# Where the attention logit of a graph layer is summed: VectorE's reduction, or copies with an accumulated sum on ScalarE

## What was changed

The sum over the features leaves VectorE's program and enters ScalarE's: for each of the 8 tiles of an octet a copy of its 64 weighted features in place, with `accum_out` for the sum. On ScalarE the attention (now with the sums ahead of it) moves behind the copy of the turned one-hots. `weigh` waits for the sums of two octets ago, as ScalarE now reads and writes its buffer.

```diff
--- before.py
+++ after.py
@@ ScalarE @@
+            def sum_logit(k):
+                d = k % 2
+                act.wait_ge(ewa_made, k + 1)
+                for t in range(OCT):
+                    last = nc.scalar.activation(ewa[d][:, t, :], ewa[d][:, t, :], ACT.Copy, accum_out=logit[d][:, t:t + 1])
+                last.then_inc(logit_made, 1)
+
             def attention(k):
                 act.wait_ge(logit_made, k + 1)
...
                     silu2(k - 3)
                 if 0 <= k - 2 < NOCT:
                     silu1(k - 2)
-                if 0 <= k - 3 < NOCT:
-                    attention(k - 3)
                 if 0 <= k - 1 < NOCT:
                     copy_turned(k - 1)
+                if 0 <= k - 3 < NOCT:
+                    sum_logit(k - 3)
+                    attention(k - 3)
@@ VectorE @@
             def weigh(k):
                 d = k % 2
                 dve.wait_ge(e2_made, k + 1)
+                if k >= 2:
+                    dve.wait_ge(logit_made, k - 1)
                 nc.vector.tensor_tensor(ewa[d][:, :, :], e2[d][:, :, :],
                                         wa[:, :].rearrange("p (t f) -> p t f", t=1).to_broadcast([P, OCT, F]),
                                         ALU.mult).then_inc(ewa_made, 1)
-
-            def sum_logit(k):
-                d = k % 2
-                dve.wait_ge(ewa_made, k + 1)
-                nc.vector.tensor_reduce(logit[d][:, :], ewa[d][:, :, :], axis=AX.X, op=ALU.add).then_inc(logit_made, 1)
...
                     weigh(k - 3)
-                    sum_logit(k - 3)
                 if k < NOCT:
                     which_node(k)
```

## The computation

```python
h = relu(layernorm(x))
radial = sum(edge_attr_3 ** 2, axis=1, keepdims=True)
edge_in = concatenate([h[row], h[col], radial], axis=1)
e = silu(edge_in @ We1 + be1)
e = silu(e @ We2 + be2)
att = sigmoid(e @ Wa + ba)          # one logit per edge: the sum that is moved
e = e * att
agg = segment_sum(e, row, num_segments=3125)
out = x + silu(concatenate([h, agg], axis=1) @ Wn1 + bn1) @ Wn2 + bn2
```

## The kernel as it stood

| | |
|---|---|
| median of the runs | 719.73 us |
| profiled execution, its own time | 720.78 us |
| its span in the trace | 719.0 us |
| busy: PE / DVE / ACT / POOL | 470.0 / 500.4 / 227.9 / 445.5 us |
| granted clock of PE, mean | 0.934 of full speed |

### Its profile

The page is one execution under the profiler, slowest core; times in us unless marked ns, Lnnn a source line. Parts: engine busy times, 40 slices in busy tenths (PEclk is TensorE's granted clock), DMA queues, the critical chain, the costliest instruction groups (busy, mean ns, idle before and its releaser), DMA issues.

```text
span 719.0 us, 19276 instructions
## 1 busy us (share of the span) xinstructions
PE 470.0 (65%) x6523; PEld 378.8 (53%) x6523; DVE 500.4 (70%) x1456; ACT 227.9 (32%) x430; POOL 445.5 (62%) x467
## 2 busy tenths in 40 slices
PE   0563365554117786768776868876777787767775
PEld 0423333322116665656665757765666666656654
DVE  5773566664014888867867688786898899878871
ACT  2221100001013434424433434343443444433332
POOL 5303567777777777777777777777777777700000
PEclk9999999999999899978998888899899999999978
DMA  5731758773243434343333244433344222031001
GB/s 156 252 105 38 241 189 247 219 217 72 75 124 91 90 102 100 76 113 89 96 97 89 62 120 101 96 93 109 78 105 107 85 71 70 29 90 46 2 2 45
DMA packets 65749, 75.31 MB, mean 105 GB/s; under 512 B 26172, under 2 KB 40010, under 8 KB 65647
## 3 DMA queue, kind: packets, MB, share of 16 engines
q1 hardware_dynamic: 42565, 39.42, 23.6%
q10 hardware_dynamic: 9770, 20.70, 7.9%
q0 software_dynamic: 13312, 13.87, 6.1%
HBM read 38.24 MB, written 35.70 MB: 103 GB/s over the span
## 4 chain that ended last, share of the span: by engine, by line
POOL 47%; issue 19%; PE 16%; DVE 8%; DMA 5%; ACT 2%; SPq 2%; POOLq 0%; DVEq 0%; ACTq 0%
POOL binned L671 47%; PE acc L1270 2%; PE z_ps L1261 2%; PE za_ps L1244 2%; PE za_ps L1252 2%; DMA binned<-rows,row_of 1%; PE acc L1127 1%; DMA b_table<-ab_parts 1%; DMA arena<-in_src_dram 1%; SPq L491 1%; DMA back<-binned 1%; ACT e L761 1%; DVE bench L1013 1%; PE z_ps L1259 1%; DVE bench L901 1%
## 5 line engine op out<-in xcount | busy, mean ns | idle before, releaser
L671 POOL DMA_INDIRECT binned<-rows,row_of x416 | 428.7, 1030 | 174.1 <-issue 165.2
L1202 PE MATMUL p_ps<-window,onehot 122*128 122x65 bf16 x416 | 59.0, 212 | 117.3 <-issue 55.3
L1013 DVE TENSOR_SCALAR bench<-count_bf,back 128x128 bf16<-128x128 bf16 x560 | 100.3, 265 | 32.1 <-DMA back<-binned 32.1
L747 ACT COPY rows<-p_ps 128x260 f32<-128x260 f32 x104 | 39.2, 377 | 257.9 <-DMA binned<-rows,row_of 147.3
L1202 PEld LDWEIGHTS p_ps<-window,onehot 122*128 122x128 bf16 x416 | 44.4, 108 | 131.7 <-issue 109.7
L1022 DVE TENSOR_TENSOR bench<-za_ps,back 128x512 f32<-128x512 f32 x70 | 48.3, 690 | 63.6 <-PE za_ps L1244 58.0
L1261 PE MATMUL z_ps<-we,e 128*128 128x128 f32 x560 | 91.7, 313 | 0.0
L761 ACT ACTIVATE e<-za_ps,be_col 128x512 f32<-128x512 f32 x70 | 48.1, 688 | 125.0 <-PE za_ps L1252 125.0
L1261 PEld LDWEIGHTS z_ps<-we,e 128*128 128x128 f32 x560 | 77.1, 213 | 17.9 <-issue 17.9
L1270 PE MATMUL acc<-message,bench 128*128 128x64 bf16 x560 | 69.6, 204 | 20.3 <-DVE message_low L1050 20.2
L1244 PE MATMUL za_ps<-ab_parts,bench 125*128 x1680 | 71.1, 205 | 11.5 <-issue 6.9
(11 more groups left out here) (189 smaller groups left out, 738.4 us busy)
## 6 DMA issues: line engine op xcount, KB each, us to landing
back<-binned SPq DMA_DIRECT2D x70, 260.0 KB
dst_bc<-dst_rows SPq DMA_DIRECT2D x104, 112.0 KB
binned<-rows,row_of POOLq DMA_INDIRECT x416
window<-b_table SPq DMA_DIRECT2D x104, 42.0 KB
binned<-zeros ACTq DMA_DIRECT2D x1, 3900.0 KB, 14.5
binned<-zeros ACTq DMA_DIRECT2D x1, 3380.0 KB, 13.5
binned<-zeros ACTq DMA_DIRECT2D x1, 3120.0 KB, 12.8
binned<-zeros ACTq DMA_DIRECT2D x1, 2860.0 KB
```

What stands on the lines that cost most here:

```text
L671: nc.gpsimd.indirect_dma_start(out=binned[g][:, :], out_offset=bass.IndirectOffsetOnAxis(ap=row_of[g][:, t:t + 1], axis=0), in_=rows[c % R ...
L1013: last = nc.vector.tensor_scalar(of_node[k % EH][:, t, :], count_bf[:, :], back[s][:, t, F:FW], None, ALU.is_equal)
L1202: nc.tensor.matmul(p_ps[:, j * FW:(j + 1) * FW], onehot[s][0:K1, edges], window[s][0:K1, HI * F:PF + 1], start=(j == 0), stop=False)
```

## Timing with the edit

Run time went up by 19.6%.

The changed kernel takes 859.69 us (median of 4 runs, 854.09 to 860.79) against 719.82 us, a ratio of 1.1956 with a 95% interval of 1.1906 to 1.2005: 140 us slower. The profiled execution has a span of 858.9 us.

A forecast was written before the change was run, and what follows sets the result against it. GpSimd's scatters bound the kernel before; the new ScalarE loop was to set an 8.35 us tick, adding 64 us before chunk 97 and 58 us behind it: 720 + 122 = 842 us, range 762 to 900 us.

The forecast's parts named there:

- The loop and its length: Loop through ScalarE, messages, sum by node, z1 turn, Silu, copies, attention: 5.95 us plus eight copies, about 8.35 us a tick.
- A copy with its sum: On ScalarE, each 64-wide copy with the sum handed out: estimated 0.3 us, 2.4 us for eight.
- messages' start to Silu's start: Part of the loop from the messages on VectorE to the first Silu on ScalarE: 3.9 us.
- whatever VectorE has free: Every tick becomes about 8.35 us through the ScalarE loop, regardless of VectorE losing its 0.69 us reduction.
- 7.1 us that GpSimd's scatters leave a tick: Up to chunk 96, 51 ticks on 68 chunks at 5.4 us per chunk: a tick may take 7.1 us for nothing.
- 51 x 1.25 = 64 us before chunk 97: Before chunk 97, 51 ticks lengthen from 7.1 to 8.35 us: 64 us, with GpSimd starting to wait for rows.
- The end: Behind chunk 97, 22 or so crowded ticks lengthen from 5.7 to 8.35 us: 58 us.
- the pace of VectorE: In the kernel before, the crowded ticks at the end were taken to run at VectorE's 5.7 us each.
- The other side: Copies fit ScalarE's wait before the Silu; VectorE's end ticks shrink 0.69 us, 15 us total, for 705 us; faster: chance 0.03.

## Looking back

### Why the prediction was right in kind, and which of its sizes were off

**The cause.** The change is 140 us slower because the eight copies, 2.05 us an octet, lie in a loop that must close once a tick (a step of the pipeline, in which each stage takes one octet of edges): attention, messages on VectorE, their sum by node on TensorE, turn of the next z1, first Silu, copy of the turned one-hots, eight copies, next attention. The tick grew from 7.09 to 9.00 us in the first 48 of 69 intervals and from 5.95 to 8.11 us in the last 21, 137 us together. VectorE's wait for the attention grew from 1.8 to 225 us. Two runs show that it is the waiting, not the work: the same copies on ScalarE with nobody waiting for their sums gave 737.1 us, 17 us over the same order without them; and the awaited copies moved ahead of the one-hot copy gave 788.0 us, with no instruction less. The new order by itself, with the sum still on VectorE, gave 719.7 us and cost nothing to speak of; it costs 72 us only with the sums in the loop.

**The loop and its length.** The prediction named this loop and put it at 8.35 us. Ticks with at most one chunk (the edges come in 104 chunks, and a tick has none, one or two chunks in it) took 8.18 us. That is so near by luck, as two errors nearly cancel. A copy with its sum was put at 0.3 us; a pair of copy and read starts every 0.24 us, so eight take 1.9 us and not 2.4. The Trainium skill ("ScalarE: Activation LUTs", What ACT_TABLE_LOAD costs) has back-to-back ACTIVATEs overlap by about 93 ns; the trace shows as much for copy and read, 247 ns and 192 ns in 0.24 us, so each overlaps the next by about 0.1 us. The other way, messages' start to Silu's start was put at 3.9 us. It took that in the changed kernel where TensorE's granted clock was 1.00 of full speed, the level of 2.4 GHz (639.84 to 643.74 us), and 4.7 us with the clock at 0.50, the level of 1.2 GHz, from the sum by node on (813.04 to 817.73 us). At 1.00 the sum by node took 1.11 us and the four turns of z1 0.64 us, at 0.50 they took 1.46 and 1.09 us. Over the stretch from 776 to 830 us the granted clock was 0.66, against 0.92 in the kernel before between 630 and 695 us. Most ticks with at most one chunk came as about 7.7 or as about 8.8 us; had all 54 taken 7.72 us, some 54 x 0.46 = 25 us would be saved, an estimate.

**The step that failed: chunks inside a tick.** The prediction took 8.35 us for every tick "whatever VectorE has free", with chunks in it or without, against 7.1 us that GpSimd's scatters leave a tick, and so expected 51 x 1.25 = 64 us before chunk 97. The 7.1 us were right (7.09 measured), but the 48 intervals there cost 92 us, as they took 9.00 us on average: 8.2 us with one chunk and 10.7 us with two, of which there are 15. These 15 are worth 15 x (10.72 - 8.35) = 36 us above the sum. The ticks had not been equal in the kernel before either, 6.1 us with at most one chunk and 9.0 us with two. In the changed kernel a two-chunk tick takes another way around: late attention, copy of the first chunk's rows, the second chunk's products into the one PSUM bank, second layer, first layer, sum by node, Silu, copies. The prediction priced chunks inside a tick at nothing.

**The end.** 22 x 2.65 = 58 us were expected for the ticks that crowd at the end; 21 intervals cost 2.16 us each, 45 us, as they took 5.95 us before and not 5.7, and 8.11 us after and not 8.35. The prediction read the tick at the end of the kernel before as "the pace of VectorE". VectorE was indeed nearly full there, with 0.33 us idle in a tick of 5.69 us, but the chain that ended last ran from Silu over second layer, first layer, sum by node and turn of z1 to the next Silu, 5.8 us with no piece of VectorE. The relief of VectorE, 46 us of busy time, therefore had little room to show even without the new loop; no run relieves VectorE alone.

**The other side.** That the copies fit into ScalarE's wait before the first Silu was the way in which it might have become faster. Copies whose sums nobody reads do fit there: ticks with at most one chunk stayed at 6.1 us. Placed there, ahead of the first Silu, the awaited copies gave 802.6 us: the Silu then waits for them, both layers on TensorE wait for the Silu, and the weighing that feeds the copies waits behind the first layer, 7.2 us around. That loop was not foreseen: 720 to 750 us had been expected of this order.

In total 64 + 58 = 122 us were forecast and 92 + 45 = 137 us came, so 842 us against 859.7 us. The total is nearer than its parts, 28 us too little before chunk 97 and 13 us too much at the end, and that is luck too.

### What to carry to other kernels

Before an operation is moved to an engine with idle time, follow its result once around the pipeline, through the in-order queues of every engine, back to itself: idle time on an engine helped little here where the next stage waited for the result. An engine that is busy for 32% can still be the wrong place, and a direct test is to run the same instructions with a result that nobody reads: 17 us here, against 140 with the results awaited. Where work comes in uneven portions per tick, price each kind of tick by its own loop and not by the mean.

### What the runs showed of the hardware

An accumulated sum on ScalarE is no free by-product: every one of the 560 copies is followed by an instruction of its own that reads the sum out, 192 ns, and the pair starts every 0.24 us, so eight 64-wide sums take 1.9 us where VectorE's one reduction over 512 takes 0.69 us. And TensorE, which waits 112 us for messages in the changed kernel and 20 us in the kernel before, also ran slower there: the eight matmuls of the second layer took 1.16 us where its granted clock was 1.00 and 2.08 us where it was 0.50, and the mean over the span was 0.849 against 0.934. Between 804.0 and 806.8 us it had no matmul to run, and between 807.2 and 808.0 us its granted clock fell from 1.00 to 0.50. Not every wait ended so (no matmul from 640.6 to 642.1 us, and the clock still at 1.00 behind that), and no run tests the waiting apart from the rest. The Trainium skill ("TensorE: Matmul & The Clock Gate", Part 1) has the array's clock at 1.2 or 2.4 GHz by how busy the engine has been recently; the trace agrees on the two levels, 0.50 and 1.00 of full speed.
